# A graph layer and a two-expert feed-forward layer: ScalarE's order in the one-expert passes and at the switch of stages

## What was changed

ScalarE's program changes in two places, and nothing else does. In a one-expert pass it now norms the tile of the pass two ahead before this pass's four relus, where it did so after them; in all other passes its order is the same. At the start of the second stage it now evicts the turn of the first tile right after norming that tile, and norms the second tile last; before, it normed both tiles, did the first tile's exponential, and then evicted the first tile's turn.

```diff
                     exps(t, c + 1)
                 if extra(t, c) is not None and runs(t, c, -1, STEPS):
                     xT_out(t, c + 1)
+                if extra(t, c) is not None and runs(t, c, -2, STEPS):
+                    norm(t, c + 2)
                 if runs(t, c, 0, STEPS):
                     relu_a(t, c)
-                if extra(t, c) is None and runs(t, c, -1, STEPS):
-                    xT_out(t, c + 1)
-                if runs(t, c, -2, STEPS):
-                    norm(t, c + 2)
-
-            for s in range(2):
-                norm(0, s)
+                if extra(t, c) is None:
+                    if runs(t, c, -1, STEPS):
+                        xT_out(t, c + 1)
+                    if runs(t, c, -2, STEPS):
+                        norm(t, c + 2)
+
+            norm(0, 0)
+            xT_out(0, 0)
             exps(0, 0)
-            xT_out(0, 0)
+            norm(0, 1)
             run_b(act, step_b)
```

## The program it belongs to

```python
def reference(x, adj, ...):
    # 128 graphs of 128 nodes with 128 features, all float32
    x = x + gnn(_layernorm(x), adj)       # layer norm, adj @ h, two 128x128 matmuls, relu, skip
    x = x + ffn(_layernorm(x))            # per row: the two best of 8 experts
    return x

def ffn(x):                               # 8 batches of 4096 x 128 in shape; 16384 rows here
    topk_scores, topk_idx = top_k(x @ Wg.T + bg, 2)
    combine = scatter(softmax(topk_scores))
    for e in range(8):
        h = relu(x @ W1[e].T + b1[e])     # 128 -> 512
        out += combine[..., e] * (h @ W2[e].T + b2[e])    # 512 -> 128
```

## The kernel as it stood

| what | value |
|---|---|
| median of 3 runs | 757.98 us (757.25 to 761.27) |
| the profiled execution's own time | 759.48 us |
| its span in the profile | 757.7 us |
| PE (TensorE matmul) busy | 715.5 us, 94% |
| DVE (VectorE) busy | 627.5 us, 83% |
| ACT (ScalarE) busy | 440.9 us, 58% |
| POOL (GpSimd) busy | 451.2 us, 60% |
| chain that ended last | PE 70%, DVE 18%, issue 4%, POOL 3%, ACT 2% |

### Profiler output for the unedited kernel

How to read it: one execution, slowest core, us unless ns; L and a number is a source line. 1 busy time by engine, 2 the same in 40 slices (tenths; PEclk the granted TensorE clock), 3 DMA queues, 4 the chain that set the end, 5 groups by cost and what they waited for, 6 DMA issues and landing times.

```text
span 757.7 us, 24887 instructions
## 1 busy us (share of the span) xinstructions
PE 715.5 (94%) x6299; PEld 689.9 (91%) x6299; DVE 627.5 (83%) x3837; ACT 440.9 (58%) x1477; POOL 451.2 (60%) x556
## 2 busy tenths in 40 slices
PE   5999999997389999999999999999999999999995
PEld 3999999997179999999999999999999999999994
DVE  4799999999958788888888888888888888876663
ACT  5999999994044444444544444444444444445884
POOL 4077777777655555555555555555566766754775
PEclk8999999999599999999999999999999999999998
DMA  5355555531421412123144433434652325361563
GB/s 150 99 152 152 162 150 151 152 109 57 138 68 54 130 53 84 53 86 110 37 134 129 157 102 98 144 100 130 210 171 72 97 66 159 114 216 43 95 126 30
DMA packets 46356, 86.02 MB, mean 114 GB/s; under 512 B 11024, under 2 KB 14864, under 8 KB 46272
## 3 DMA queue, kind: packets, MB, share of 16 engines
q1 hardware_dynamic: 29232, 55.47, 25.6%
q0 software_dynamic: 17040, 29.60, 14.1%
HBM read 183.28 MB, written 18.94 MB: 267 GB/s over the span
## 4 chain that ended last, share of the span: by engine, by line
PE 70%; DVE 18%; issue 4%; POOL 3%; ACT 2%; DMA 1%; POOLq 0%; SPq 0%; DVEq 0%; ACTq 0%
PE bank L1342 18%; PE bank L1319 18%; PE bank L1351 15%; PE bank L1327 15%; PE bank L1305 3%; DVE ystat L784 3%; POOL routed_rows L561 2%; DVE xstat L769 2%; DVE rows_s L833 2%; DVE which L863 2%; DVE top L856 1%; DVE hot L886 1%; DVE mv L791 1%; DVE mv L777 1%; ACT xl_s L661 1%
## 5 line engine op out<-in xcount | busy, mean ns | idle before, releaser
L726 ACT ACTIVATE h_a<-bank,w1a 128x128 f32<-128x128 f32 x512 | 146.5, 369 | 247.2 <-PE bank L1319 247.2
L594 POOL DMA_INDIRECT out_rows<-y_s,xin x128 | 126.1, 986 | 159.8 <-DVE y_s L1147 152.2
L1155 DVE TENSOR_SCALAR h_b<-bank,w1b 128x128 f32<-128x128 f32 x512 | 144.1, 344 | 26.6 <-PE bank L1327 25.8
L561 POOL DMA_INDIRECT routed_rows<-rows_s,place_i x128 | 124.7, 974 | 67.1 <-issue 42.1
L577 POOL DMA_INDIRECT xin<-routed_rows,place_in x128 | 124.4, 972 | 44.7 <-issue 44.7
L1342 PE MATMUL bank<-w2a,h_a 128*128 128x128 f32 x1024 | 135.8, 276 | 4.0 <-issue 3.8
L1319 PE MATMUL bank<-xT,w1a 128*128 128x128 f32 x1024 | 135.4, 275 | 1.1 <-ACT xT L736 1.1
L1351 PE MATMUL bank<-w2b,h_b 128*128 128x128 f32 x1024 | 135.3, 275 | 0.0
L1327 PE MATMUL bank<-xT,w1b 128*128 128x128 f32 x1024 | 135.3, 275 | 0.0
L1342 PEld LDWEIGHTS bank<-w2a,h_a 128*128 128x128 f32 x1024 | 124.6, 192 | 5.0 <-issue 4.6
L1319 PEld LDWEIGHTS bank<-xT,w1a 128*128 128x128 f32 x1024 | 124.6, 192 | 1.3 <-ACT xT L736 1.3
(11 more groups left out here) (161 smaller groups left out, 1283.2 us busy)
## 6 DMA issues: line engine op xcount, KB each, us to landing
w2a<-in_w SPq DMA_DIRECT2D x128, 320.0 KB
w2b<-in_w SPq DMA_DIRECT2D x128, 320.0 KB
w1a<-in_w SPq DMA_DIRECT2D x128, 258.0 KB
w1b<-in_w SPq DMA_DIRECT2D x128, 258.0 KB
x_in<-in_x SPq DMA_DIRECT2D x32, 256.0 KB
adj_in<-in_adj SPq DMA_DIRECT2D x32, 256.0 KB
w2x<-in_w SPq DMA_DIRECT2D x7, 320.0 KB, 3.8
routed_rows<-rows_s,place_i POOLq DMA_INDIRECT x128
```

What stands on the lines that cost most here:

```text
L561: pool.indirect_dma_start(out=routed, out_offset=bass.IndirectOffsetOnAxis(ap=place_i[:, r, b:b + 1], axis=0), in_=rows_s[:, r, b, :].bitc ...
L594: pool.indirect_dma_start(out=out, out_offset=bass.IndirectOffsetOnAxis(ap=xin[:, r, META_ID:META_ID + 1].bitcast(I32), axis=0), in_=y_s[: ...
L726: last = nc.scalar.activation(h_a[:, p, k * P:(k + 1) * P], ps_ha[p][:, k * P:(k + 1) * P], ACT.Relu, bias=b1[:, H + k:H + k + 1])
L1155: last = nc.vector.tensor_scalar(h_b[:, p, k * P:(k + 1) * P], ps_hb[p][:, k * P:(k + 1) * P], w1b_s[p][:, H + k:H + k + 1], 0.0, ALU.add, ...
```

## Expected

The prediction took a loop through ScalarE's norm and relus to bound the one-expert passes, and TensorE the main passes. Sum: 757.98 - 2.6 (end) - 0.75 (switch) = 754.6 us, range 752.9 to 756.8.

## Measured

The edit saved 0.66% of the run time.

| | before | after |
|---|---|---|
| median, 5 runs each | 757.98 us (757.0 to 761.27) | 753.25 us (752.04 to 753.93) |
| profiled execution: own time, span | 759.48, 757.7 us | 753.35, 751.6 us |
| PE, DVE, ACT, POOL busy | 715.5, 627.5, 440.9, 451.2 us | 711.6, 627.2, 440.0, 450.1 us |

The ratio of the times is 0.9934, with a 95% interval from 0.9911 to 0.9956: faster by 0.66%, within the range that was forecast. The diff moves the lines behind it by three, so the turn's L1305 is L1308 here, `first_a` L1322 and `second_a` L1345.

What follows compares the result with a forecast made beforehand.

Steps and rivals of the forecast that it cites:

- this wait: One-expert passes: the turn's weight load waits 4.7 us in all for ScalarE's norm, closing a 2.11 us loop per pass.
- a second round: One-expert passes: turn, eviction, norm, relus, second matmuls across two passes, about 3.9 us; saves 0.17 us in 25 passes, 4.2 us.
- GpSimd would take back 1.6 of the 4.2 us: End of kernel: GpSimd's 27 adding scatters, 1.88 us each, may not follow the faster passes; only 2.6 us counted.
- the switch: Start of the second stage: first turn evicted at once, so the first matmuls start 0.75 us earlier, and this stays.
- the delayed relus: One-expert passes: relus cost TensorE 0.1 us more than the turn's wait, 27 times, about 760.0 us; slower given 0.05.

## Afterwards

### Why the prediction was right, and which of its terms was off

The main cause of the gain is the new place of the norm in the 27 one-expert passes at the end. Before, each engine's program order made a round: ScalarE's norm of a tile, its turn (transpose) on TensorE, ScalarE's eviction of the turned tile, the four relus, and only then the next norm, 2.11 us in all, while TensorE's own sixteen matmuls and one turn take 1.90 us. With the norm ahead of the relus the passes went from 2.11 to 1.97 us, and the stretch from the first to the last result of these passes from 53.98 to 50.60 us. With this part of the change alone the kernel took 754.49 us, against 757.56 us for the kernel before in the same set of runs: 3.1 us less, where the medians of the whole change lie 4.7 us apart. Its trace shows these passes at 50.64 us.

- **That this wait bounds the passes, and that the change removes it: right.** It was read from one row, the turn's weight load waiting 4.7 us for the norm; after the change that wait is 0.0. With the norm behind three of the four relus the passes took 50.59 us, as with the norm ahead of all four: this round is then, by an estimate from the trace before (0.57 us norm to turn, 0.54 us turn to relus, 0.75 us for three relus), 1.86 us, shorter than TensorE's 1.90 us. That is how a round behaves, and not how a cost per relu would.
- **That a second round would take over, at about 1.93 us per pass: right in kind, 0.04 us low.** After the change the relus stand behind the norm, start later, and the second matmuls of every other pass wait for them. The round across two passes (second weights, first weights, turn, eviction, norm, relus, and the second weights again) measures 3.94 us, from the delayed load at 711.35 us to the next delayed one at 715.29 us; the prediction had added it up to "about 3.9 us" and halved a little less than that. A pass gained 0.14 us, over the 24 passes from the first to the third-last result 3.4 us, where the sum had about 0.17 us in 25 passes, 4.2 us. This round is read from the trace; no run shortened it alone.
- **That GpSimd would take back 1.6 of the 4.2 us: wrong; this term was mis-sized.** The prediction feared that GpSimd's adding scatters, 1.88 us each, would not follow the faster passes, and counted 2.6 us; the traces show 3.4 us from first to last result, and GpSimd took nothing of it back. After the change the scatters do stand back to back for long stretches, at 1.86 us, but 1.86 us is still below the 1.97 us of a pass. With each scatter made 0.58 us lighter, the passes took 50.59 us as well. Part of GpSimd's waiting was feared to be for earlier scatters, and so to stay; but from the start of the first of the 27 scatters to the start of the last it took 53.7 us before and 49.2 us after, so most of this waiting did shrink. The last three scatters do set the last 11.4 us of the kernel, from the third-last result to the end, but before the change as well as after it.
- **That the switch would give 0.75 us: right where it acts, open at the end.** The first turn is now evicted at once, and the first matmuls of the second stage came 0.75 us earlier in a trace with this part alone. The time of that kernel was 757.21 us against 757.56 us before, and its interval (ratio 0.9980 to 1.0003) holds both 0.75 us and nothing.
- **That the delayed relus might cost more than the turn's wait had, for about 760.0 us: it did not come.** This was the forecast's strongest way to a slower kernel. The relus do become the later wait, but only in every other pass, and a pass is 0.14 us shorter than before, not 0.1 us longer.
- **How near the sum came.** The forecast was 754.6 us and the median is 753.25 us, 1.35 us less. For the one-expert passes two errors partly cancel: 0.8 us too much from the second round, 1.6 us too little from GpSimd, 0.8 us too little in all. That the second error was not felt in full is luck. The prediction also gave the larger chance, 0.54, to a change within 0.5%, and 0.41 to the class that came (0.66% faster, interval 0.44 to 0.89%). The other 0.6 us are within what the kernel varies by: the traces of before and after differ by 0.9 us ahead of the first turn and 1.1 us in the main passes, and both stretches differ as much between kernels that have the same order there. The stalls of the main passes, at most some 1.4 us each, stand nearly all ahead of the second weights, several at about the same time in most traces but of different length; the change has not removed them, and what causes them stays open.

The share of time that the matmuls are busy would not have shown the cause. Between the first and last one-expert result they were busy 53.54 of 53.98 us before and 50.17 of 50.60 us after, 99% both times; TensorE's weight loads were busy 48.93 us (91%) and 48.36 us (96%). The Trainium skill says in "Perfetto Trace Analysis", section "Identifying the Most-Contended Engine", that matmul busy time is a poor measure of how close TensorE is to its limit and that the busy share of the weight loads is a better one; here the trace agrees, with 91% before, when there was a wait in each pass, against 96%.

### What to carry to other kernels

Where engines hand a tile around and each keeps its program order, add up every round that comes back to its own start, one pass later or two, and compare it with the busiest engine's own time per pass: in these runs the longest set the pass. Moving an instruction within one engine's order helps only until the next round or the engine itself binds, so look for that one before counting the whole wait as gained. In these runs an engine that was nearly back to back, GpSimd with 1.86 us per scatter, cost the passes nothing, because its own time per pass was below the round's 1.97 us; it did hold the end, where its last scatters follow one another.

### What the runs showed of the hardware

An adding scatter of 128 rows kept GpSimd busy 1558 ns, the same scatter without the addition 976 ns, with 0.30 us from one to the next where nothing else held it. And ScalarE's instructions overlap: in the one-expert passes before the change four relus of 374 ns on average took 1.14 us from first start to last end, not 1.50 us, so each overlapped the next by about 0.12 us. The Trainium skill, "ScalarE: Activation LUTs", section "What ACT_TABLE_LOAD costs", gives about 93 ns for back-to-back instructions; the trace shows somewhat more.
